# A vision tower of four layers and a final attention stage on one core: the final stage's first chunks placed inside the layers' last two steps

### Which function is being tuned?

```python
for i in range(4):                                    # the layers
    h = ln(x) * g + b
    x = x + softmax(q k^T / 8) v @ Wo[i] + bo[i]      # 4 heads of 64
    x = x + gelu(ln(x) @ W1[i] + b1[i]) @ W2[i] + b2[i]
h = ln(x) * g_f + b_f
# the final stage: one head of 128 units
q, k, v = lrelu(h Wq + bq), lrelu(h Wk + bk), lrelu(h Wv + bv)
s = where(sum(|h|) of the key == 0, -2**32 + 1, q k^T / sqrt(128))
h = ln(h + gamma * ln_1e-8(softmax(s) v + h) + beta)
w = h wr + br                                         # the 7 heaviest tokens pass an MLP
h = ln(h + h + selected(w) * (gelu(h w1 + b1) w2 + b2))
```

### What was edited?

Functions are moved in each engine's list; `projected` is split into `queries_keys` and `values_made`, and the probabilities-by-values of chunk 1 get their own place in PSUM (columns 34 to 67 instead of 0 to 33), so that those of chunks 0 and 1 may stand side by side. The moved function bodies are otherwise unchanged.

```diff
+        def ps_pv(c):
+            return ps[:, 4:8, 2 * TOK:4 * TOK] if c == 1 else ps[:, 4:8, 0:2 * TOK]
# ScalarE, in the layers' loop over k, and behind it
+                if k == FINAL:
+                    queries_keys(0)
                 if round_of(k, 7) is not None:
                     g_out(k - 1)
...
+                if k == FINAL - 1:
+                    act.wait_ge(s["fin_in"], 16)
+                    magnitude(0)
...
+            values_made(0)
+            magnitude(1)
+            values_out(0)
             mlp_ln(PAIRS - 1)
             mlp_exp(PAIRS - 1)
-            magnitude(0)
-            projected(0)
+            final_exponential(0)
+            projected(1)
+            magnitude(2)
             burst(ROUNDS - 1)
-            for st in range(2, FINAL_STEPS):
+            final_exponential(1)
+            values_out(1)
+            queries_keys(2)
+            next_rstd(PAIRS - 2)
+            values_made(2)
+            magnitude(3)
+            for st in range(4, FINAL_STEPS):
...
-                if st == 3:
+                if st == 4:
                     next_rstd(PAIRS - 1)
# TensorE
             def mlp_variance(k):
+                if k == ITEMS - 1:
+                    pe.wait_ge(s["dadd"], 1)
...
+                if k == FINAL - 1:                # end of the layers' step 31
+                    pe.wait_ge(s["fin_in"], 16)
+                    project(0)
+                    values(0)
...
-            mlp_variance(ITEMS - 1)
-            project(0)
-            values(0)
-            hidden(PAIRS - 2)
-            hidden(PAIRS - 1)
             final_scores(0)
             value_tokens(0)
+            hidden(PAIRS - 2)
+            mlp_variance(ITEMS - 1)
             project(1)
+            values(1)
+            hidden(PAIRS - 1)
+
+            final_scores(1)
+            value_tokens(1)
+            project(2)
             mlp_out(PAIRS - 2)
             mlp_out(PAIRS - 1)
-            values(1)
             next_variance(PAIRS - 2)
-            for st in range(3, FINAL_STEPS):
+            values(2)
+            final_scores(2)
+            value_tokens(2)
+            next_variance(PAIRS - 1)
+            project(3)
+            values(3)
+            probabilities_by_values(0)
+            probabilities_by_values(1)
+            for st in range(5, FINAL_STEPS):
# VectorE
+                if k == FINAL - 1:
+                    final_norm(0)
                 if k < ITEMS:
                     softmax_sum(k)
+                if k == FINAL - 1:
+                    final_norm(1)
+                if k == FINAL:
+                    final_norm(2)
...
-            final_norm(0)
+            masked(0)
             mlp_normalised(PAIRS - 1)
-            final_norm(1)
+            final_sum(0)
+            final_norm(3)
+            final_transposed(0)
...
+            masked(1)
+            stream_mlp(PAIRS - 2)
+            stream_mlp(PAIRS - 1)
+            final_sum(1)
+            final_transposed(1)
+            for st in range(4, FINAL_STEPS):      # attended(0) and attended(1) both in st 5
# GpSimd: both last squares of the MLP stream in front of the probabilities of chunk 1
-                if c < 2:
-                    p = PAIRS - 2 + c
+                if c == 1:
+                    for p in range(PAIRS - 2, PAIRS):
```

More of the change, by code:

```diff
@@ L199, in vit_tower @@
         ps_val = ps[:, 2, 256:256 + CC]
-        ps_pv = ps[:, 4:8, 0:2 * TOK]
+        def ps_pv(c):
+            return ps[:, 4:8, 2 * TOK:4 * TOK] if c == 1 else ps[:, 4:8, 0:2 * TOK]
         WIDE = 2 * CC
@@ L418, in hidden, with magnitude, queries_keys, values_made @@
                 act.activation(z[:, :, w * WIDE:(w + 1) * WIDE], ps_z(p), ACT.Gelu, bias=b1_f[:, l:l + 1]).then_inc(s["z"], 1)
+            def magnitude(c):
+                act.wait_ge(s["dh"], c + 1)
+                act.activation(chunk(sq, c), chunk(h, c), ACT.Abs).then_inc(s["ka"], 1)
+            def queries_keys(c):
+                n = slice(c * CC, (c + 1) * CC)
+                act.wait_ge(s["qps"], c + 1)
+                act.activation(Q[:, :, n], ps_qk[:, :, 0:CC], ACT.Prelu, bias=fcol[:, 0:1], alpha=0.2).then_inc(s["qa"], 1)
+                act.activation(K[:, :, n], ps_qk[:, :, CC:2 * CC], ACT.Prelu, bias=fcol[:, 1:2], alpha=0.2).then_inc(s["qa"], 1)
+            def values_made(c):
+                act.wait_ge(s["vps"], c + 1)
+                act.activation(hp[:, c * CP:(c + 1) * CP, 0:TOK], ps_val.rearrange("p (m t) -> p m t", t=TOK), ACT.Prelu, bias=col[:, BV:BV + 1],
+                               alpha=0.2).then_inc(s["va"], 1)
+            def values_out(c):
+                act.wait_ge(s["vtp"], c + 1)
+                act.activation(htok[:, 2 * c:2 * c + 2, :], ps_ft.rearrange("p (i c) -> p i c", i=2), ACT.Copy).then_inc(s["vtk"], 1)
+            def final_exponential(c):
+                act.wait_ge(s["dsub"], c + 1)
+                act.activation(ex[:, 4 * c:4 * c + 4, :], ex[:, 4 * c:4 * c + 4, :], ACT.Exp, scale=UNITS ** -0.5).then_inc(s["dex"], 1)
+            def projected(c):
+                queries_keys(c)
+                values_made(c)
             u_out(0)
@@ L498, in norm_rstd @@
                 act.activation(wide(rstd, g), wide(lnv, g), ACT.Exp, scale=-0.5).then_inc(s[rs], 1)
+            values_made(0)
+            magnitude(1)
+            values_out(0)
             mlp_ln(PAIRS - 1)
             mlp_exp(PAIRS - 1)
-            magnitude(0)
-            projected(0)
+            final_exponential(0)
+            projected(1)
+            magnitude(2)
             burst(ROUNDS - 1)
-            for st in range(2, FINAL_STEPS):
-                if st - 1 < NCH:
+            final_exponential(1)
[5 more added lines that the diff above has]
+            for st in range(4, FINAL_STEPS):
+                if 4 < st <= NCH:
                     magnitude(st - 1)
@@ L522, in _ @@
                     projected(st - 1)
-                if st == 2:
-                    next_rstd(PAIRS - 2)
             act.preload_act_table_set("gelu_apprx_tanh_and_others")
@@ L828, in mlp_out, with project @@
                 mm.then_inc(s["yps"], 1)
+            def project(c):
+                pe.wait_ge(s["dh"], c + 1)
+                if c:
+                    pe.wait_ge(s["qa"], 2 * c)
+                else:
+                    pe.wait_ge(s["u"], ITEMS)
+                    pe.wait_ge(s["tk"], ITEMS)
+                for w in range(2):
+                    for f in range(2):
+                        r = slice(64 * f, 64 * f + 64)
+                        mm = pe.matmul(ps_qk[:, f, w * CC:(w + 1) * CC], wqk[r, f, w, :], h[r, c * CC:(c + 1) * CC], start=True, stop=True)
+                mm.then_inc(s["qps"], 1)
@@ new lines, in values, with value_tokens @@
+            def values(c):
+                if c == 0:
+                    pe.wait_ge(s["sub"], ITEMS)
+                    pe.wait_ge(s["ff"], NCH + PAIRS - 3)
+                if c:
+                    pe.wait_ge(s["vtk"], c)
+                pe.matmul(ps_val, wv, chunk(h, c), start=True, stop=True).then_inc(s["vps"], 1)
+            def value_tokens(c):
+                pe.wait_ge(s["va"], c + 1)
+                if c:
+                    pe.wait_ge(s["vtk"], c)
+                for i in range(2):
+                    m = c * CP + 4 * i
+                    mm = pe.transpose(ps_ft[:, i * 128:i * 128 + 128], hp[:, m:m + 4, :].rearrange("p a k -> p (a k)"), ident)
+                mm.then_inc(s["vtp"], 1)
@@ new lines, in final_scores @@
+            def final_scores(c):
+                pe.wait_ge(s["ka"], c + 1)
+                pe.wait_ge(s["qa"], 2 * (c + 1))
+                if c:
+                    pe.wait_ge(s["dadd"], c)
+                if c < 2:
+                    pe.wait_ge(s["fln"], PAIRS - 1 + c)
+                for a4 in range(4):
+                    for f in range(2):
+                        pe.matmul(ps_key[32 * a4:32 * a4 + 32, 2 * f * TOK:2 * (f + 1) * TOK], ones_q[:, 32 * f:32 * f + 32],
+                                  sq[:, :].rearrange("p (m t) -> p m t", t=TOK)[:, c * CP + a4:(c + 1) * CP:4, :], start=True, stop=True)
+                for i in range(2):
+                    for f in range(2):
+                        for a4 in range(4):
+                            m = c * CP + 4 * i + a4
+                            w = slice((2 * f + i) * TOK, (2 * f + i + 1) * TOK)
+                            mm = pe.matmul(ps_fs[32 * a4:32 * a4 + TOK, w], Q[:, f, m * TOK:(m + 1) * TOK],
+                                           K[:, f, m * TOK:(m + 1) * TOK], start=True, stop=True)
+                mm.then_inc(s["dsc"], 1)
@@ new lines, in probabilities_by_values @@
+            def probabilities_by_values(c):
+                st = c + 3
+                pe.wait_ge(s["dpt"], c + 1)
+                pe.wait_ge(s["vtk"], c + 1)
+                if c >= 2:
+                    pe.wait_ge(s["pvs"], c)
+                if c == 0:
```

(110 more changed lines are left out.)

### Where does the old version spend its time?

The page is one execution under the profiler, slowest core; times in us unless marked ns, Lnnn a source line. Parts: engine busy times, 40 slices in busy tenths (PEclk is TensorE's granted clock), DMA queues, the critical chain, the costliest instruction groups (busy, mean ns, idle before and its releaser), DMA issues.

```text
span 337.9 us, 12129 instructions
## 1 busy us (share of the span) xinstructions
PE 283.3 (84%) x5288; PEld 207.5 (61%) x5288; DVE 207.6 (61%) x488; ACT 226.5 (67%) x431; POOL 71.4 (21%) x131
## 2 busy tenths in 40 slices
PE   3899999999769988988888888888987787856894
PEld 3899988999547655656555565554654465633451
DVE  3656877686766746757477574775745557642235
ACT  1546879989556686676866759567595777732485
POOL 5020000000022224333143331433313233220000
PEclk9999999999996999999999999999999979985698
DMA  7999999970000000000000000000000000000001
GB/s 292 430 432 422 433 422 353 328 290 0 2 2 2 4 2 4 4 2 2 5 2 2 2 4 2 3 2 3 4 2 2 2 2 4 3 2 2 1 2 66
DMA packets 3971, 29.90 MB, mean 89 GB/s; under 512 B 720, under 2 KB 1232, under 8 KB 1744
## 3 DMA queue, kind: packets, MB, share of 16 engines
q1 hardware_dynamic: 3920, 29.14, 21.5%
HBM read 28.57 MB, written 0.56 MB: 86 GB/s over the span
## 4 chain that ended last, share of the span: by engine, by line
PE 33%; DVE 26%; ACT 25%; POOL 6%; issue 6%; DMA 3%; SPq 0%; POOLq 0%; ACTq 0%
ACT sqp L314 6%; PE ps L574 4%; DVE pt L1211 3%; ACT arena L418 3%; ACT L423 3%; PE ps L711 3%; POOL pn L1421 3%; DMA hp<-in_pk 3%; DVE hp L1194 3%; PE ps L799 2%; DVE arena L1231 2%; DVE sqp L1096 2%; PE ps L726 2%; ACT arena L413 2%; DVE sm L1204 2%
## 5 line engine op out<-in xcount | busy, mean ns | idle before, releaser
L314 ACT ACTIVATE sqp<-arena 128x3072 f32<-128x3072 f32 x16 | 44.2, 2760 | 14.7 <-DMA arena<-in_x 14.6
L574 PE MATMUL ps<-arena,wp 128*64 128x128 f32 x768 | 47.1, 280 | 2.2 <-DMA arena<-in_x 2.2
L574 PEld LDWEIGHTS ps<-arena,wp 128*64 128x64 f32 x768 | 43.0, 140 | 3.5 <-issue 1.7
L741 PE MATMUL ps<-arena,vo_all 128*128 128x136 f32 x256 | 38.4, 294 | 4.0 <-ACT arena L407 3.8
L741 PEld LDWEIGHTS ps<-arena,vo_all 128*128 128x128 f32 x256 | 32.7, 194 | 10.9 <-ACT arena L407 10.8
L1096 DVE TENSOR_TENSOR sqp<-sqp 128x1536 f32<-128x1536 f32 x16 | 28.1, 1756 | 15.4 <-ACT sqp L314 15.2
L413 ACT ACTIVATE arena<-arena 128x272 f32<-128x272 f32 x32 | 13.7, 429 | 31.5 <-DVE arena L1231 31.4
L1211 DVE STREAM_TRANSPOSE pt<-pn 128x512 f32<-128x512 f32 x32 | 22.6, 707 | 14.3 <-POOL pn L1421 14.3
L1421 POOL TENSOR_TENSOR pn<-arena,ri 128x272 f32<-128x272 f32 x32 | 21.3, 665 | 46.8 <-DVE ri L1206 46.8
L711 PE MATMUL ps<-hp,mu_all 64*64 64x136 f32 x256 | 27.6, 302 | 2.8 <-POOL hs L1399 2.8
L714 PE MATMUL ps<-hs,mu_all 64*64 64x136 f32 x256 | 27.6, 303 | 0.0
(11 more groups left out here) (185 smaller groups left out, 597.3 us busy)
## 6 DMA issues: line engine op xcount, KB each, us to landing
arena<-in_x SPq DMA_DIRECT2D x16, 1536.0 KB, 10.6
pt<-in_pk SPq DMA_DIRECT2D x1, 1280.0 KB, 15.3
pk<-in_pk SPq DMA_DIRECT2D x1, 642.0 KB, 8.4
pk<-in_pk SPq DMA_DIRECT2D x1, 606.0 KB, 8.4
out<-arena SPq DMA_DIRECT2D x4, 136.0 KB, 1.7
hp<-in_pk SPq DMA_DIRECT2D x1, 408.0 KB, 3.5
hp<-in_pk SPq DMA_DIRECT2D x1, 384.0 KB, 8.9
wimg<-x SPq DMA_DIRECT2D x2, 4.2 KB, 1.9
```

The lines of the kernel that those rows point to most:

```text
L314: act.activation(sqp[:, q % 2, :], xin[:, q % RING, :, :].rearrange("p k n -> p (k n)"), ACT.Square).then_inc(s["squares"], 1)
L574: mm = pe.matmul(ps_patch(c)[64 * f:64 * f + 64, :], wp[:, HALF * h2 + j, :], xin[:, q % RING, j, f * PC:(f + 1) * PC], start=(h2 == 0 and ...
L741: mm = pe.matmul(ps_o, vo_all[:, l, hd * 128:hd * 128 + 128], G[:, c, :, :, :].rearrange("p (i h) a t -> p i h (a t)", h=HEADS)[:, :, hd, ...
```

### What were the times without the change?

| | |
|---|---|
| time, median of 3 runs | 339.39 us (338.71 to 341.62) |
| profiled execution: its own time, its span | 339.6 us, 337.9 us |
| mean granted TensorE clock over the span | 0.957 |
| PE, PEld, DVE, ACT, POOL busy | 84%, 61%, 61%, 67%, 21% |
| last attention output of the layers added to the stream (start) | 262.79 us |
| last chunk's projections of the final stage begin (L887) | 292.49 us |

### Did it help?

The edit saved 0.68% of the run time.

| | median | range | runs |
|---|---|---|---|
| before | 340.19 us | 337.17 to 349.28 us | 18 |
| after | 337.79 us | 335.11 to 345.25 us | 18 |

The ratio is 0.9932, 95% interval 0.9905 to 0.9958: 2.3 us less (1.4 to 3.2). Another set of runs of the same pair gave 0.9897 (0.982 to 0.9974).

The account below looks back on a forecast made before the run. The prediction held no engine full where the change acts and took the GELU burst as the fixed point. One chunk gained, less burst delay and a second product, 3.4 - 1.0 - 0.2 = 2.2 us, gave 337.2 us, between 335.2 and 339.2.

Parts of the forecast that it names:

- norms, projections and queries of the first chunks fit into idle stretches of the layers: Layers' last steps: chunk 0's work and norms of chunks 1 and 2 fill gaps of 0.99 to 2.44 us, layers not slowed.
- the burst is the fixed point: ScalarE's last GELUs, 3.91 us with both table loads, during which the final stage stands nearly still.
- one chunk is gained, worth 3.4 us on average: Final stage: it gains one chunk against the burst, not two, worth 3.4 us on average.
- the burst would start 1.0 us later: Ahead of the burst: last variance waits for chunk 0's scores and mask, ScalarE does more; estimated delay 1.0 us.
- The second part: ScalarE ahead of the burst: chunk 1's exponential, queries, keys, values and one more magnitude, within the 1.0 us delay.
- the second product of probabilities and values costs 0.2 us: The step after the burst: a second such product there costs some 0.2 us.
- The sum: Whole kernel: 3.4 - 1.0 - 0.2 = 2.2 us off, from 339.4 to 337.2 us.
- from chunk 3 on the steps are as before: Final stage from chunk 3: steps unchanged, set by ScalarE and the semaphore chain.
- the lead stays to the end: Final stage from chunk 3 to the end: the lead of 2.2 us is kept.
- a steadier TensorE under the burst might keep the clock up: TensorE during the burst: steadier work could keep its clock up and give another microsecond, counted in the range.
- its chunk steps: Final stage before the change: 3.95 us from chunk 1 to 2 and 2.86 us from 2 to 3.

Follow-up runs that it names:

- second profile of before: The kernel before, run once more with no edit to get another profile; the execution took 338.46 us.

### Why the prediction held, and which of its terms did not

The main cause of the measured 2.3 us (ratio 0.9932, 1.4 to 3.2 us) is where ScalarE's last burst of GELUs lies in the order. With the clock full in both kernels, and counted from the last addition of the layers, the changed kernel begins the scores of final chunks 3 to 6 by 2.66 to 2.74 us sooner. The lead has two halves. With the moves into the layers' last steps alone the burst starts 1.31 us sooner and so do chunks 1 to 6 behind it: 1.30 us at chunk 3, and some 0.8 us in the time (ratio 0.9976, 0.9938 to 1.0014, which includes no change). Putting one chunk more ahead of the burst on top of it brings chunk 3 3.32 us nearer to the burst (9.12 us behind its start instead of 12.44), and starts the burst 1.96 us later than with the moves alone (4.37 against 2.41 us), which leaves the other 1.36 us at chunk 3 (14.85 - 13.49). The order gains nothing without the moves: with the new order but nothing moved into the layers the burst started 5.74 us later than before, in part because TensorE was at half clock there (0.50), and the kernel took 342.4 us, a ratio of 1.0032 (0.9985 to 1.0079). The granted clock does not make the gain: its mean over the whole kernel was 0.961 in the runs of either kernel that go into a ratio (22 of before, 14 of the change).

Point by point:

- That norms, projections and queries of the first chunks fit into idle stretches of the layers: right. The last two additions of the layers lie 3.1 us apart in both kernels, and TensorE's idle time of 1.33 us ahead of the last mixed values shrank to 0.23 us.
- That the burst is the fixed point: right as far as tested. With one copy of 1.11 us added ahead of it in the changed kernel, the burst came 1.00 us later and the next chunk 1.03 us later; from the chunk after that on a fall of the clock adds to it. In this kernel a burst costs 3.9 us with its two table loads, 1.28 us each; the Trainium skill, ScalarE: Activation LUTs, section "What ACT_TABLE_LOAD costs", has about 1283 ns for the load, and the traces agree (1.28 us). The same section adds a drain of about 1380 ns per switch; the traces here show none: in a profile of the changed kernel the load begins at 268.38 us and the GELUs behind it at 269.68 us, 1.30 us later.
- That one chunk is gained, worth 3.4 us on average: right in size. In the second profile of before the steps from chunk 1 to 2 and 2 to 3 take 4.07 and 2.85 us, 3.46 us on average. Measured from the start of the burst, chunk 3 comes 3.31 us sooner (9.12 instead of 12.43).
- That the burst would start 1.0 us later: this term was too large. It is 0.65 us (4.37 against 3.72). The last variance starts 1.50 us behind the last addition instead of 0.95 us, 0.55 us later. The prediction named the scores and the mask of chunk 0 for it, but the mask was not the last wait: in the profile at full clock it was added by 265.12 us, while TensorE was in pair 14's first MLP product, which the change also puts ahead of this variance, from 264.85 to 265.51 us, where the variance starts. The second part was overrated: ScalarE's list between the last norm and the burst grew only from 1.35 to 1.48 us, because the chunk-0 work that used to stand there had moved into the layers, as the new chunk-1 work came in. The prediction counted what came in and not all that went out.
- That the second product of probabilities and values costs 0.2 us: the two together take 0.84 us where one took 0.45, so 0.4 us, twice the size. What such changes cost in all at chunk 3 is less, 3.46 - 0.65 - 2.66 = 0.15 us.
- The sum was thus 2.2 us predicted, 2.7 us at full clock by the profiles, and 2.3 us in the time. The predicted and the measured time agree better than their terms. The difference of 0.4 us between profiles and time lies inside the interval and is not explained. So it is in part luck that 2.2 and 2.3 us lie so close.
- That from chunk 3 on the steps are as before: right, 3.15, 4.10 and 3.61 us in the changed kernel against 3.17, 4.16 and 3.61. That ScalarE and the semaphore chain set them is wrong for some: from chunk 3 to 4 the chain that ended last runs over TensorE alone, but for 0.22 us in which it waits for nothing seen; from chunk 4 to 5 it passes VectorE and ScalarE.
- That the lead stays to the end: right where the clock is full, as far as chunk 6, the last that can be compared so. It is not so at half clock. In the first profile of the change TensorE stayed at half clock from about 273 to 291 us, the steps from chunk 2 to 6 took 4.8 to 5.5 us each instead of 3.2 to 4.1, and at chunk 4 the lead was gone (19.92 us against 19.32 and 19.92 us in the two profiles of before).
- That a steadier TensorE under the burst might keep the clock up: not borne out. Behind the burst the clock fell in one of two profiles of before and in one of two of the change. What decides it stays open.

One reading was at fault although it did no harm: the prediction took its chunk steps from a stretch of the first profile where TensorE was at half clock. That profile puts chunk 3 at 16.75 us behind the last addition, 0.6 us later than at full clock, and against it the change seems to gain 3.3 us.

### What carries over to other kernels?

When an engine has a block that all later work must pass, such as a burst between two table loads, count the list ahead of it both ways: a stage put in front of it gains about a whole step (3.3 us here), and what it adds to the lists and waits ahead is taken off that (1.96 us). Work that can be moved further ahead still, into idle time of the stage before, is worth about what it shortens that list (1.3 us here), and it is what makes the reorder pay. To compare two profiles that differ by a microsecond or two, count from an event that both have just ahead of the change, and look at the clock of the stretch first: here it changed a lead of 2.7 us into 3.5 us in one pair of profiles, and into nothing in another.

### What did the hardware show that was not expected?

TensorE's clock was not a function of the order of work alone. Two executions of the same kernel before had the same idle time of 1.22 us just behind the burst, and in one the granted clock went to half there, in the other it stayed full. Two executions of the changed kernel differed more: 20 us of the final stage with a mean clock of 0.57 in one and 1.00 in the other. The windows from 272 to 292 us, the first profile and then the second:

```profile
272.00:292.00 20.00, 19.36 (x419) 14.14 (x422) 10.49 (x43) 11.51 (x35) 3.82 (x9) 0.57 0.02 4
```

```profile
272.00:292.00 20.00, 16.71 (x478) 12.47 (x478) 13.49 (x55) 15.09 (x46) 6.40 (x14) 1.00 0.01 4
```

At half clock TensorE reads as busier (19.4 against 16.7 us of 20) while it gets less done (419 against 478 recorded multiplications): it had been waiting in part for ScalarE and VectorE, and became the engine that the others wait for. This stage has little room on TensorE at full clock and none at half. Which of the two a run gets was not found out. The Trainium skill, TensorE: Matmul & The Clock Gate, section "Part 1: The HAM clock gate", has the clock follow TensorE's recent activity, judged in windows that run freely and do not start with the kernel, so that the point of a change varies from run to run. Two levels and a variation between runs are what the traces show; that the windows are the reason no run here shows.
